# First operator: products 0 and 1 added onto products 2 and 3 by an accumulating DMA, with a second pair of buffers

**Trace summary.** The page is one execution under the profiler, slowest core; times in us unless marked ns, Lnnn a source line. Parts: engine busy times, 40 slices in busy tenths (PEclk is TensorE's granted clock), DMA queues, the critical chain, the costliest instruction groups (busy, mean ns, idle before and its releaser), DMA issues.

```text
span 1502.6 us, 20741 instructions; the slowest of 8 cores (1496.8 to 1502.6 us)
## 1 busy us (share of the span) xinstructions
PE 1332.0 (89%) x7507; PEld 374.9 (25%) x7507; DVE 1386.2 (92%) x1372; ACT 600.0 (40%) x1416; POOL 1285.8 (86%) x554
## 2 busy tenths in 40 slices
PE   6788999979999979999988899998799999899997
PEld 3222222213322222222222222222132222222221
DVE  4799999988999989999999999998999999799997
ACT  4444444452333323455434443445333332333331
POOL 0599999969999967887779999997899998588877
PEclk9899999989999999999989999999899999899999
DMA  8200000011223324555410000000122233233342
GB/s 246 69 17 25 18 26 17 26 31 45 70 67 76 78 75 153 184 178 185 127 71 17 25 17 26 17 26 17 45 69 67 73 81 72 85 111 111 115 123 94
DMA packets 130206, 111.79 MB, mean 74 GB/s; under 512 B 79704, under 2 KB 117624, under 8 KB 130104
## 3 DMA queue, kind: packets, MB, share of 16 engines
q1 hardware_dynamic: 130104, 110.46, 25.2%
HBM read 51.06 MB, written 58.98 MB: 73 GB/s over the span
## 4 chain that ended last, share of the span: by engine, by line
DVE 27%; issue 27%; POOL 26%; PE 17%; ACT 2%; DMA 1%; DVEq 0%; SPq 0%; POOLq 0%; ACTq 0%
POOL prod L587 26%; DVE prod L1124 19%; PE acc L1299 5%; PE spread L1289 4%; DVE spread L1124 4%; PE acc L1363 2%; PE p_chain L1213 2%; DVE prod L1017 2%; DMA img_a<-in_x 1%; PE acc L1268 1%; PE p_chain L1204 1%; DVE img_a L1033 1%; ACT img_b L696 1%; PE acc L1218 1%; DVE p_norm L860 0%
## 5 line engine op out<-in xcount | busy, mean ns | idle before, releaser
L587 POOL TENSOR_TENSOR prod<-prod 128x1024 f32<-128x1024 f32 x550 | 1285.6, 2364 | 209.7 <-DVE prod L1124 106.5
L1124 DVE SCALAR_TENSOR_TENSOR prod<-img_a,cf,spread 128x1024 f32<-128x1024 f32 x521 | 644.8, 1275 | 43.5 <-PE spread L1289 36.2
L1289 PE MATMUL spread<-filters,wcopy 54*128 54x512 bf16 x1944 | 385.2, 393 | 129.5 <-DVE prod L1124 63.1
L1124 DVE SCALAR_TENSOR_TENSOR prod<-img_b,cf,spread 128x1024 f32<-128x1024 f32 x324 | 396.0, 1275 | 17.1 <-PE spread L1289 15.1
L1363 PE MATMUL acc<-img_b,wconv 64*64 64x512 f32 (+3 forms) x1728 | 339.6, 608 | 0.0
L1289 PEld LDWEIGHTS spread<-filters,wcopy 54*128 54x128 bf16 x1944 | 96.1, 93 | 684.5 <-issue 378.4
L1268 PE MATMUL acc<-prod,consts_a 128*128 128x512 f32 x360 | 203.1, 651 | 9.9 <-POOL prod L587 6.7
L1299 PE MATMUL acc<-prod,consts_a 64*64 64x512 f32 x1440 | 195.6, 615 | 1.0 <-DVE prod L1124 1.0
L614 ACT ACTIVATE rstd<-p_chain,consts_a 128x256 f32<-128x256 f32 x108 | 51.2, 474 | 252.9 <-PE p_chain L1213 252.9
L629 ACT ACTIVATE parts<-p_norm 128x256 bf16<-128x256 f32 x108 | 41.4, 384 | 246.4 <-DVE p_norm L860 246.4
L696 ACT ACTIVATE img_b<-prod 64x512 f32<-64x512 f32 x144 | 91.2, 633 | 34.6 <-POOL prod L587 32.9
(11 more groups left out here) (107 smaller groups left out, 793.8 us busy)
## 6 DMA issues: line engine op xcount, KB each, us to landing
parts_dram<-parts SPq DMA_DIRECT2D x108, 192.0 KB, 1.9
y_dram<-img_a SPq DMA_DIRECT2D x36, 512.0 KB, 4.2
kept<-y_dram SPq DMA_DIRECT2D x36, 512.0 KB, 5.0
result_dram<-result SPq DMA_DIRECT2D x36, 512.0 KB, 5.7
img_a<-in_x SPq DMA_DIRECT2D x20, 772.0 KB, 8.1
filters<-parts_dram SPq DMA_DIRECT2D x216, 54.0 KB
img_a<-in_x SPq DMA_DIRECT2D x4, 869.0 KB, 7.6
wconv<-in_wconv SPq DMA_DIRECT2D x1, 288.0 KB, 7.9
```

The source lines that it names most:

```text
L587: nc.gpsimd.tensor_tensor(out=dst, in0=dst, in1=prod[:, slots[tap], :], op=ALU.add).then_inc(sum_step, 1)
L1124: nc.vector.scalar_tensor_tensor(out=dst, in0=patch, scalar=cf[:, min(ddf, 1), tap:tap + 1], in1=flat(spread[buf][:]), op0=ALU.mult, op1=A ...
L1289: mm = nc.tensor.matmul(spread[(par + pos) % 2][:, chunk * BANK:(chunk + 1) * BANK], lhsT=wcopy[c, tap, :], rhs=filters[c, par, :], start= ...
```

**Old kernel.**

| | before |
|---|---|
| time, median of 3 (lowest to highest) | 1506.39 us (1503.56 to 1560.14) |
| profiled execution: time / span of the slowest core | 1504.35 / 1502.6 us |
| spans of the 8 cores | 1496.8 to 1502.6 us |
| granted clock of TensorE, mean of each core | 0.973 to 0.979 |
| VectorE busy | 1386.2 us, 92% |
| TensorE busy | 1332.0 us, 89% |
| GpSimd busy | 1285.8 us, 86%, 554 instructions |
| ScalarE busy | 600.0 us, 40% |
| chain that ended last, by engine | VectorE 27%, issue 27%, GpSimd 26%, TensorE 17% |
| DMA, mean over the span | 74 GB/s |
| DMAs issued by GpSimd | none |

**Computes.**

```python
def _ddf_mul(x, cf, sf):                       # 1st operator
    xp = jnp.pad(x, ((0, 0), (0, 0), (PAD, PAD), (PAD, PAD)))
    out = jnp.zeros_like(x)
    for t in range(K * K):                     # nine taps
        u, v = (t // K, t % K)
        patch = xp[:, :, u:u + H, v:v + W]
        out = out + patch * cf[:, :, t, None, None] * sf[:, t:t + 1, :, :]
    return out

# layer 0
out = _ddfpack(x, ...)                         # 1st operator, ends in _ddf_mul
out = jnp.where(out >= 0, out, NEG_SLOPE * out)
out = jax.lax.conv_general_dilated(out, Wc, window_strides=(1, 1), padding='SAME', ...)
y = x + out + bc
# layer 1
result = y + ddf_pack2(relu(ddf_pack1(y)))     # 2nd and 3rd operator
```

**Change tried.** In tiles 3 to 16 of the first operator GpSimd issues one accumulating DMA that adds products 0 and 1 (1 MB together) onto products 2 and 3. VectorE keeps one gather, of product 5 onto product 4, and GpSimd makes five additions: 6, then 2 and 3 (after a wait for the DMA), then 7 and 8. The DMA of a tile is issued ahead of the last addition of the tile before, once its first four products are there. Products 0 and 1 alternate between two pairs of slots; the second pair is the memory of `kept`, the residual's buffers, which only the third operator reads. Products 2 to 8 keep one slot each. Tiles 0, 1, 2 and 17 and the other operators stay as they were.

```diff
--- before.py
+++ after.py
@@ -69,7 +69,6 @@
 PAIRED = (1, 3)
 TOTAL = None
 ADDS_OWN = ((TOTAL, 3), (5, 4), (TOTAL, 6), (5, 7), (TOTAL, 8), (TOTAL, 5))
-ADDS_LIGHT = ((TOTAL, 2), (TOTAL, 3), (5, 4), (TOTAL, 6), (5, 7), (TOTAL, 8), (TOTAL, 5))
 ADDS_SHARED = ((TOTAL, 1), (5, 2), (TOTAL, 3), (5, 4), (TOTAL, 5))
 ADDS_ITEMS = ((TOTAL, 1), (TOTAL, 2), (5, 4), (TOTAL, 3))
 ADDS_SPLIT = ((8, 4), (TOTAL, 3), (7, 6), (8, 5), (TOTAL, 7), (TOTAL, 8))
@@ -83,8 +82,9 @@
 ITEMS_NEXT = {0: 5, 1: 7, 2: 8, 3: TOTAL}
 BANK = 512
 SLOTS_0 = {0: 2, 2: 3, 3: 3, 4: 4, 5: 5, 6: 6, 7: 7, 8: 8}
-SLOTS_LIGHT = {**SLOTS_0, 3: 2}
-LIGHT = tuple(i for i in range(3, TILES - 2) if i % 3 == 2)
+ADDS_FOLD = ((TOTAL, 6), (TOTAL, 2), (TOTAL, 3), (TOTAL, 7), (TOTAL, 8))
+SLOTS_FOLD = ({0: 2, 1: 3, 2: 4, 3: 5, 4: 6, 6: 7, 7: 8, 8: 9}, {0: 10, 1: 11, 2: 4, 3: 5, 4: 6, 6: 7, 7: 8, 8: 9})
+FOLD_FIRST, FOLD_LAST = 3, TILES - 2
 START = 3
 EARLY = 3
 SPLITS = ((0, 0), (1, 0))
@@ -151,7 +151,7 @@
         img_b = sb("img_b", [P, IMG])
 
 
-        prod = sb("prod", [P, 10, TILE])
+        prod = sb("prod", [P, 12, TILE])
         result = sb("result", [P, 2, TILE])
         wsum = prod[0:C, 2, 0:(TAPS + 1) * C]
         squares = sb("squares", [P, CELLS])
@@ -206,7 +206,7 @@
         cf_std = sb("cf_std", [P, 1])
         cf_inv = sb("cf_inv", [P, 1])
         cf = sb("cf", [P, 2, TAPS])
-        kept = sb("kept", [P, 2, TILE])
+        kept = prod[:, 10:12, :]
 
 
         spread = [pb(f"spread{i}", [P, TILE]) for i in range(2)]
@@ -262,6 +262,7 @@
         spread_ready = sem("spread_ready")
         product_ready = sem("product_ready")
         sum_step = sem("sum_step")
+        folded = sem("folded")
         dve_sum_step = sem("dve_sum_step")
         acc_ready = sem("acc_ready")
         residual_joined = sem("residual_joined")
@@ -313,21 +314,25 @@
                 return ADDS_LAST
             if unscaled(im, ddf, i):
                 return ADDS_SPLIT
-            if light(ddf, i):
-                return ADDS_LIGHT
+            if folds(ddf, i):
+                return ADDS_FOLD
             return ADDS_OWN if alone(ddf, i) else ADDS_ITEMS if ddf == 2 else ADDS_SHARED
 
-        def light(ddf, i):
-
-            return ddf == 0 and i in LIGHT
+        def folds(ddf, i):
+
+            return ddf == 0 and FOLD_FIRST <= i <= FOLD_LAST
+
+        def folds_done(im, i):
+
+            return (im * (FOLD_LAST - FOLD_FIRST + 1) + i - FOLD_FIRST + 1) * 16
 
         def slots_of(ddf, i):
 
-            return SLOTS_LIGHT if light(ddf, i) else SLOTS_0 if alone(ddf, i) else SLOTS_2 if ddf == 2 else SLOTS
+            return SLOTS_FOLD[i % 2] if folds(ddf, i) else SLOTS_0 if alone(ddf, i) else SLOTS_2 if ddf == 2 else SLOTS
 
         def gathered(ddf, i):
 
-            return () if not alone(ddf, i) else PAIRED[:1] if light(ddf, i) else PAIRED
+            return (5,) if folds(ddf, i) else PAIRED if alone(ddf, i) else ()
 
         def added(im, ddf, i=0):
 
@@ -560,6 +565,14 @@
         def _(pool):
             pool.wait_ge(weights_ready, 1)
 
+            def fold(im, i):
+
+                slots = SLOTS_FOLD[i % 2]
+
+                pool.wait_ge(product_ready, (im * PER_IMAGE + i) * TAPS + 4 + PRIMED)
+                nc.gpsimd.dma_start(prod[:, slots[2]:slots[3] + 1, :], prod[:, slots[0]:slots[1] + 1, :],
+                                    accum_op=ALU.add).then_inc(folded, 16)
+
             def step(im, ddf, i, par):
 
                 own = alone(ddf, i)
@@ -568,6 +581,11 @@
                 positions = list(order(im, ddf, i))
                 last_add = {}
                 for k, (into, tap) in enumerate(adds(im, ddf, i)):
+                    if folds(ddf, i) and folds(ddf, i + 1) and (into, tap) == ADDS_FOLD[-1]:
+                        fold(im, i + 1)
+                    if folds(ddf, i) and tap == 2:
+
+                        pool.wait_ge(folded, folds_done(im, i))
                     fresh = [t for t in (into, tap) if t is not TOTAL and t not in last_add]
                     if own and into is TOTAL and TOTAL not in last_add:
 
@@ -587,6 +605,8 @@
                     nc.gpsimd.tensor_tensor(out=dst, in0=dst, in1=prod[:, slots[tap], :],
                                             op=ALU.add).then_inc(sum_step, 1)
                     last_add[into] = last_add[tap] = k
+                if not folds(ddf, i) and folds(ddf, i + 1):
+                    fold(im, i + 1)
 
             for im in range(IMAGES):
                 for ddf in range(DDFS):
@@ -1086,13 +1106,19 @@
                             if (count := freed(im, ddf, i, slot)) is not None:
 
                                 dve.wait_ge(sum_step, count)
+                            if folds(ddf, i - 2) and pos == 0:
+
+                                dve.wait_ge(folded, folds_done(im, i - 2))
+                            if i == FOLD_LAST + 1 and ddf == 0 and pos == 0:
+
+                                dve.wait_ge(folded, folds_done(im, FOLD_LAST))
                             if ddf == 0 and i == 0 and pos == 0 and not split:
 
                                 dve.wait_ge(cf_step, (im * DDFS + 1) * CF_STEPS)
                             if ddf == 0 and i == 0 and tap == 1:
 
                                 dve.wait_ge(tile_done, im * (2 * TILES) + PRIMED - 1)
-                            if own and tap == 1 and (ddf == 0 and i >= 2 or ddf == 1 and i < 2):
+                            if own and tap == (5 if folds(ddf, i) else 1) and (ddf == 0 and i >= 2 or ddf == 1 and i < 2):
 
                                 dve.wait_ge(columns_done, im * TILES + ddf * TILES + i - 1 + PRIMED)
                             if ddf == 1 and 2 <= i < EARLY + 2 and tap == (1 if own else 0):
@@ -1135,9 +1161,12 @@
                             if tap in gathered(ddf, i):
 
                                 dve.wait_ge(product_ready, n * TAPS + pos + 1 + PRIMED)
-                            if own and tap == 1:
+                            if folds(ddf, i):
+                                if tap == 5:
+                                    gather(ddf, i, tap, slots_of(ddf, i)[4], prod[:, par, :], buf)
+                            elif own and tap == 1:
                                 gather(ddf, i, tap, SLOTS_0[0], prod[:, par, :], buf)
-                            if own and tap == 3 and not light(ddf, i):
+                            elif own and tap == 3:
                                 gather(ddf, i, tap, SLOTS_0[2], prod[:, SLOTS_0[3], :], buf)
                             if split and ddf == 0 and pos == 6:
                                 sum_piece(X_BY_DVE[1])
@@ -1280,7 +1309,7 @@
                 pe.wait_ge(product_ready, n * TAPS + pos - 1 + PRIMED)
                 if pos >= 2 and (held := order(im, ddf, i)[pos - 2]) in gathered(ddf, i):
 
-                    pe.wait_ge(pair_ready, pairs_summed(im, ddf, i) + PAIRED.index(held) + 1)
+                    pe.wait_ge(pair_ready, pairs_summed(im, ddf, i) + gathered(ddf, i).index(held) + 1)
                 if unscaled(im, ddf, i - 1) and pos < 2:
 
                     pe.wait_ge(pair_ready, pairs_summed(im, ddf, i - 1) + pos + 1)
```

**Outcome.** New time over old: 1.0127, so slower.

| | before | after |
|---|---|---|
| time, median (lowest to highest) | 1504.97 us (1503.23 to 1560.14) | 1522.99 us (1520.16 to 1525.25) |
| ratio after / before, 95% interval | | 1.0127 (1.0108 to 1.0146) |
| profiled execution: time of the slowest core's span | 1502.6 us | 1523.5 us |
| VectorE busy | 1386.2 us | 1373.0 us |
| GpSimd busy | 1285.8 us | 1231.5 us |

What follows compares the result with a forecast made beforehand. The prediction took a GpSimd loop as the bound: 9.1 us to the DMA's landing + 7.1 us of additions = 16.2 us a tile, 1.2 us over before, 34 us over 28 tiles. It forecast 1540 us, range 1479 to 1615 us.

Steps and rivals of the forecast that it cites:

- VectorE would set 14.1 us a tile if nothing else held: First operator, tiles 3 to 16: VectorE needs 14.1 us for a tile with one gather, 0.5 us idle time included.
- The loop through GpSimd: Tiles 3 to 16: DMA issue to landing 9.1 us, then three additions 7.1 us before the next issue, 16.2 us a tile.
- That this loop sets the time, nearly all of it on the path: First operator: the 16.2 us GpSimd loop exceeds VectorE's 14.1 us, and nearly all of the added 34 us lengthens the kernel.
- VectorE waits for the additions of products 2 and 3: Tiles 3 to 16: slots of products 2 and 3 are single, so VectorE waits for their additions; no separate size given.
- The strongest way to the other side: DMA lands in 7 us or less with cheap issuing, loop hides behind VectorE: 0.9 us saved a tile, 25 us off, 1481 us.
- 34 us in all, 1.2 us in each of 28 tiles: First operator, changed tiles: each takes 16.2 us, 1.2 us more than the 15.0 us of before; 34 us over 28 tiles.

**Why the time moved as forecast, but not for the reason given.**

The kernel went from 1505 to 1523 us (ratio 1.0127, 1.0108 to 1.0146). The main cause is an order of work on ScalarE that had been harmless: the rounding of a filter part that TensorE takes in before product 8 stands behind four activations that wait for GpSimd's last addition to the tile before. With the rounding put ahead of them the changed kernel took 1501.3 us, and TensorE's waits for it fell from 22.2 to 1.1 us in 150 us; the same edit in the kernel before left it at 1505.2 us. The rounding used to be ready 0.06 us before TensorE took it in; in a settled tile of the changed kernel TensorE came to it some 0.7 us earlier after VectorE's normalisation and the rounding came some 0.55 us later, so it waited 1.28 us. In the settled tiles this cost little against the kernel before (2.4 us in twenty tiles), but it held back what the change gave there: with the new order they took 14.5 us in place of 15.2 us on average.

- **VectorE would set 14.1 us a tile if nothing else held.** Right to within 0.2 us, but reached only with three obstacles removed: with the new order, other slots for products 2, 3, 4 and 6, and half of the DMA a tile took 14.29 us, of which VectorE was idle for some 0.35 us.
- **The loop through GpSimd: issue, landing, additions 2, 3 and 7, next issue.** It exists: with ScalarE's order changed, which brings it to light, it was 14.35 us, not the forecast 16.2 us. Mis-sized was the time to landing: 9.1 us were allowed (7.9 us carried on from the 192 KB and 512 KB stores, 1.2 us for issuing and reading what is added onto), 7.0 us were measured. The three additions took 7.3 us, where 7.1 us were forecast.
- **That this loop sets the time, nearly all of it on the path.** This is the step that failed. With the DMA halved to 512 KB (product 0 left out of the sum) it landed in 4.6 in place of 7.0 us, and the kernel took 1522.7 us, as before the halving. What set the 15.13 us of a settled tile (from the fifth changed tile on) is a loop of 30.25 us for two tiles: GpSimd's additions up to the last one, 13.33 us, ScalarE and TensorE, 4.24 us, VectorE from product 8 to product 6, 12.68 us.
- **VectorE waits for the additions of products 2 and 3.** Hardly: in a settled tile the addition of product 3 ended about 1 us before VectorE started the next product 3, without a wait for GpSimd. Only in the first tiles were there such waits (1.23 us in the second changed tile).
- **The strongest way to the other side: the DMA lands in 7 us and the time is 1481 us.** The condition came true, with 7.0 us to landing and 0.9 us for the issue, and the time didn't follow: 1523 us. It took the new order and the new slots as well to bring the kernel to 1494.3 us, and half of the DMA besides to bring it to 1485.1 us. A forecast that frees an engine has to look at all that this engine and its partners hold in order, not at the new loop alone.
- **34 us in all, 1.2 us in each of 28 tiles.** The measured 17 us in these tiles lie otherwise: 14.6 us in tiles 3 to 6 of the two images and 2.4 us in the other twenty tiles. Two errors, a loop forecast too long and another one missed, came out with the right sign: that the forecast got the direction is luck. That the loss is so unevenly spread wasn't foreseen.

What the first tiles lost has two parts that the runs separate. One is the slot of product 3 in the first changed tile, which had to wait 4.01 us for the last addition of the tile before; other slots took 4.6 us off the changed tiles of both images, 5.1 us where the new order was in as well (the kernel went from 1501.3 to 1494.3 us there). The larger part went with the new order: 9.5 us in the first four changed tiles of the two images. There a lower clock followed one of TensorE's waits, as the trace of the changed kernel, core 0, shows from the rounding that it waited for:

```profile
122.62 0.40 PE L1271 MATMUL p_norm<-parts,minus 128*128 128x256 bf16 x1 [2.53 <-ACT parts L654]
...
123.48 1.54 PE L1392 MATMUL acc<-img_b,wconv 128*64 128x384 f32 x4
```

The first matmul after 2.53 us of idle time took 0.40 us, where it takes 0.28 us at the full 2.4 GHz, and four convolution matmuls took 1.54 us, where they took 0.87 us at 139.90 us. The granted clock between 122.6 and 128.3 us was 0.53, next to the lower level of 1.2 GHz. Not every wait brought it: the same matmul one tile later followed 1.72 us of idle time and took 0.28 us. Between 90 and 155 us the mean granted clock was 0.89, before the change 1.00, with the new order 0.97, and with the new order and slots 1.00. The Trainium skill, page "TensorE: Matmul & The Clock Gate", section "HAM oscillation — how this bites in real kernels", tells of a kernel whose matmuls wait for their data in every round of a loop and start the next round at half clock. The trace agrees in this one place (0.53 granted, 1.54 against 0.87 us). How much of the 9.5 us is the clock and how much the wait itself was not separated.

The change does pay once these two obstacles are gone: 1494.3 us, 0.9937 (0.9918 to 0.9955) of the kernel before, for 24 us less work on VectorE in 28 tiles (20 gathers of 1.21 us).

**What to carry to other kernels.**

Work taken from the busiest engine, or moved on it, can make late what used to arrive just in time: before such a change, follow each in-order engine beside it and look for steps whose result comes less than the saved time ahead of its use (here less than 0.1 us between the rounding and the matmul that takes it in, against a wait of 1.13 us for a gather that TensorE had just ahead of it and then lost). An instruction that waits for the slow partner should stand behind, not ahead of, one that the fast engine needs soon. And where some tiles get another layout of buffers, look at the first of them: its slots are freed in the order of the old layout.

**What the runs showed of the hardware.**

- The accumulating DMA within the on-chip memory landed in 7.0 us for 1 MB (6.9 to 8.8 us) and in 4.6 us for 512 KB: 2.4 us for 512 KB more, 218 GB/s, and, on a line through these two sizes, some 2.2 us that don't depend on the size. The Trainium skill, page "DMA: Bandwidth & Descriptors", section "Anatomy of one DMA — SWDGE (gpsimd) path", gives some 2.0 us plus the bytes at 436 GB/s for a DMA that GpSimd issues; by that 1 MB would take an estimated 4.4 us. The fixed part agrees; the rate here is half of it, and the measurement decides. That an accumulating DMA reads its destination as well may be the reason; no run tested it.
- Issuing it is shown as 0.88 us on GpSimd; the next addition started 0.61 us after the start of the issue and took 2.66 us in place of 2.36 us, so a DMA costs GpSimd about 0.9 us in all.
- GpSimd's additions took 2.36 us with or without the DMA beside them (the one right behind the issue apart; median of all 2.37 us before and after), and VectorE's products 1276 ns (before 1275 ns): no contention is seen.
